# A two-layer CIN on eight cores: the first loads regrouped, the fold in two halves, half of chunk 0's turns loaded

### Which function is being tuned?

```python
# x: (1024, 32, 64) f32; w0: (128, 1024), w1: (128, 2048), biases of 128
hidden = x
for i, (w, b) in enumerate([(w0, b0), (w1, b1)]):
    z = einsum('bhd,bfd->bhfd', hidden, x).reshape(B, -1, 64)
    y = relu(einsum('bcd,oc->bod', z, w) + b[None, :, None])
    if i == 0: hidden, direct = y[:, :64], y[:, 64:]
    else:      direct = y
    finals.append(direct)
return concatenate(finals, axis=1).sum(-1)      # (1024, 192)
```

### What does the change do?

The arrays `x_base` and chunk 0's rows become one (`x_first`), and so do both layer 1 weight arrays, the square weights and the biases (`w_first`), read in two DMAs each; the first half of the weights is loaded ahead of x. The fold is done by halves. The threefold rows are dropped: chunks 0 and 1 take their squares from `x_row`, with square weights in a second order of fields, and the subtraction for these weights goes from VectorE to GpSimd. Only turns of groups 0 and 1 of chunk 0 are made on VectorE; groups 2 and 3 are loaded. A seventh dummy matmul is added, the zeros shrink to 128 columns, two of layer 2's weight quarters are rounded at other places, and `x_sq` and the last quarter are loaded behind the swap.

```diff
-ROUND_W2_AT, LOW_W2_AT = (3, 4, 8), (3, 7, 8)
+ROUND_W2_AT, LOW_W2_AT = (3, 5, 7), (3, 5, 7)
-WARM = 6
+WARM = 7
-        zeros = sb("zeros", [P, C])
+        zeros = sb("zeros", [P, SIZE])
...
+            def load_w1(i):
+                at = slice(W1_AT[i], FIRST_W if i else W1_AT[1])
+                sp.dma_start(raw_w1[:, at], w_first[:, at]).then_inc(s_w1[i], 16)
...
-            sp.dma_start(x_base[:, :], x_turn0).then_inc(s_base, 16)
+            load_w1(0)
+            sp.dma_start(x_base[:, :], x_first[:, 0:C]).then_inc(s_base, 16)
             load_row(0)
-            load_x_three(0)
-            sp.dma_start(raw_w1a[:, :, :], w1a).then_inc(s_w1, 16)
-            sp.dma_start(raw_w1b[:, :, :], w1b).then_inc(s_w1, 16)
-            sp.dma_start(raw_wsq[:, :], wsq).then_inc(s_wsq, 16)
-            sp.dma_start(biases[:, :], bias).then_inc(s_wsq, 16)
+            load_w1(1)
             load_row(1)
             load_rot(1, 0)
-            load_x_three(1)
             load_rot(1, 1)
             load_w2(0)
+            load_rot(0, 2)
             load_w2(1)
+            load_rot(0, 3)
+            load_row(2)
             load_w2(2)
-            load_row(2)
+            swap(0)
+            load_x_sq(0)
             load_w2(3)
-            load_x_sq(0)
-            swap(0)
...
                 if step.layer == 1 and step.chunk == 0:
-                    pe.wait_ge(s_folded, 1)
+                    pe.wait_ge(s_folded, step.k + 1)
...
             def square_alone(chunk):
-                act.wait_ge(s_three[chunk], 16)
-                act.activation(sq_parts[:, chunk % SQ_BUF, :], x_three[:, chunk, :], ACT.Square).then_inc(s_sq, 1)
+                act.wait_ge(s_row[chunk % XBUF], loaded(chunk))
+                row = x_row[:, chunk % XBUF, :]
+                act.activation(sq_parts[:, chunk % SQ_BUF, :], row[0:SQ_ROWS, :], ACT.Square).then_inc(s_sq, 1)
...
-            pool.wait_ge(s_w1, 32)
-            pool.tensor_tensor(folded_w1[:, :, :], raw_w1a[:, :, :], raw_w1b[:, :, :], ALU.add)\
-                .then_inc(s_folded, 1)
+            for i in range(2):
+                pool.wait_ge(s_w1[i], 16)
+                half = raw_w1[:, W1_AT[i]:W1_AT[i] + 2 * HALF_W1]
+                pool.tensor_tensor(folded_w1[:, i * PAIR:(i + 1) * PAIR, :].rearrange("p t o -> p (t o)"),
+                                   half[:, 0:HALF_W1], half[:, HALF_W1:2 * HALF_W1], ALU.add).then_inc(s_folded, 1)
             low_square(0)
+            pool.wait_ge(s_folded, 2)
+            pool.wait_ge(s_sql, 1)
+            pool.wait_ge(s_wqhigh, 1)
+            low = slice(2 * QUAD, 3 * QUAD)
+            wq_low = wq[low, :, :].rearrange("p s o -> p (s o)")
+            pool.tensor_tensor(wq_low, raw_w1[low, SQ_AT:BIAS_AT], wq_low.bitcast(F32), ALU.subtract).then_inc(s_wqlow, 1)
...
             product(STEPS[1])
-            dve.wait_ge(s_w1high, 2)
-            low = slice(2 * QUAD, 3 * QUAD)
-            dve.tensor_tensor(wq[low, :], raw_wsq[low, :], wq[low, :].bitcast(F32),
-                              ALU.subtract).then_inc(s_w1low, 1)
-            turn(2)
             for step in STEPS[T1 // PAIR:]:
-                if step.n == 3 * T1 // PAIR:
-                    turn(3)
```

More of the change, by code:

```diff
@@ L42 @@
 GROUPS = NROT // PAIR
+TURNED = 2
 ROW_STEP, ROT_STEP = 4, 8
@@ L78 @@
 LOW_LAG = {DVE: LOW_LAG_DVE, POOL: LOW_LAG_POOL}
-WARM = 6
+WARM = 7
+HALF_W1 = PAIR * SIZE
+W1_AT = (0, 2 * HALF_W1)
+SQ_AT, BIAS_AT = 4 * HALF_W1, 4 * HALF_W1 + 2 * SIZE
+FIRST_W = BIAS_AT + 2
 class Step:
@@ L162, in wait, with build @@
         eng.wait_ge(sem, value)
-def build(nc, x_rots, x_rows, x_own, x_thrice, x_turn0, w1a, w1b, wsq, w2, bias, out_direct, out_top):
+def build(nc, x_rots, x_rows, x_own, x_first, w_first, w2, out_direct, out_top):
     with ExitStack() as ctx:
@@ L184, in build @@
         x_sq, sq = sb("x_sq", [P, C]), sb("sq", [P, C])
-        x_three = sb("x_three", [SQ_ROWS, SQ_ALONE, C])
         sq_high, sq_low = sb("sq_high", [P, SQ_BUF, C], F32R), sb("sq_low", [P, SQ_BUF, C], F32R)
@@ L194, in build @@
         sum_top = sb("sum_top", [P, CORE_BATCH])
-        raw_w1a, raw_w1b = sb("raw_w1a", [P, T1, SIZE]), sb("raw_w1b", [P, T1, SIZE])
+        raw_w1 = sb("raw_w1", [P, FIRST_W])
         folded_w1 = sb("folded_w1", [P, T1, SIZE])
         w1h, w1l = sb("w1h", [P, T1, SIZE], F32R), sb("w1l", [P, T1, SIZE], F32R)
-        raw_wsq, wq = sb("raw_wsq", [SQ_ROWS, SIZE]), sb("wq", [SQ_ROWS, SIZE], F32R)
+        wq = sb("wq", [SQ_ROWS, 2, SIZE], F32R)
         raw_w2 = sb("raw_w2", [P, T2, SIZE])
         w2h, w2l = sb("w2h", [P, T2, SIZE], F32R), sb("w2l", [P, T2, SIZE], F32R)
-        biases = sb("biases", [P, 2])
-        zeros = sb("zeros", [P, C])
+        zeros = sb("zeros", [P, SIZE])
         y1, y2 = ps("y1", [P, C]), ps("y2", [P, Y2BUF, C])
@@ L210, in build @@
         s_zeros = sem("s_zeros")
-        s_w1 = sem("s_w1")
-        s_wsq = sem("s_wsq")
+        s_w1 = [sem(f"s_w1_{i}") for i in range(2)]
         s_w2 = [sem(f"s_w2_{i}") for i in range(4)]
@@ L216, in build @@
         s_w1low = sem("s_w1low")
+        s_wqhigh = sem("s_wqhigh")
+        s_wqlow = sem("s_wqlow")
         s_w2high = sem("s_w2high")
@@ L231, in build @@
         s_x_sq = sem("s_x_sq")
-        s_three = [sem(f"s_three{b}") for b in range(SQ_ALONE)]
         s_sq_high = sem("s_sq_high")
@@ L254, in loaded, with rots_loaded, bias_of @@
             return 16 * (chunk // XBUF + 1)
-        def rots_loaded(chunk):
-            return 16 * (chunk // XBUF + (chunk % XBUF > 0))
+        def rots_loaded(chunk, g):
+            turned = chunk % XBUF == 0 and g < TURNED
+            return 16 * (chunk // XBUF + (not turned))
         def slot(step):
             return step.n % RING
+        def bias_of(layer, rows):
+            at = BIAS_AT + layer - 1
+            return raw_w1[rows, at:at + 1]
         def group_chunks(g):
@@ L296, in load_row @@
             def load_row(chunk):
-                sp.dma_start(x_row[:, chunk % XBUF, :], x_rows[bass.ds(chunk * P, P), :])\
-                  .then_inc(s_row[chunk % XBUF], 16)
+                row = x_rows[bass.ds(chunk * P, P), :] if chunk else x_first[:, C:2 * C]
+                sp.dma_start(x_row[:, chunk % XBUF, :], row).then_inc(s_row[chunk % XBUF], 16)
+            def load_w1(i):
+                at = slice(W1_AT[i], FIRST_W if i else W1_AT[1])
+                sp.dma_start(raw_w1[:, at], w_first[:, at]).then_inc(s_w1[i], 16)
             def load_rot(chunk, g):
@@ L302, in load_rot @@
                 sp.dma_start(to, x_rots[bass.ds((chunk * GROUPS + g) * P, P), :]).then_inc(s_rot[chunk % XBUF][g], 16)
-            def load_x_three(chunk):
-                sp.dma_start(x_three[:, chunk, :], x_thrice[bass.ds(chunk * SQ_ROWS, SQ_ROWS), :])\
-                  .then_inc(s_three[chunk], 16)
             def load_x_sq(g):
@@ L367, in _ @@
                     sp.wait_ge(s_row_ps, step.chunk + 1)
+                    if step.chunk < SQ_ALONE:
+                        sp.wait_ge(s_sq, 2 * (step.chunk + 1))
                     load_row(ahead)
@@ L415, in high_part @@
                 if step.layer == 1 and step.chunk == 0:
-                    pe.wait_ge(s_folded, 1)
+                    pe.wait_ge(s_folded, step.k + 1)
+                if step.layer == 1 and step.kind != NATIVE:
+                    pe.wait_ge(s_w1high, 1)
+                    pe.wait_ge(s_w1low, 1)
                 if step.kind == NATIVE:
@@ L450, in squares @@
                 if chunk == 0:
-                    pe.wait_ge(s_w1high, 2)
-                    pe.wait_ge(s_w1low, 2)
+                    pe.wait_ge(s_wqhigh, 1)
+                    pe.wait_ge(s_wqlow, 1)
                 if chunk < SQ_ALONE:
@@ L458, in squares @@
                     pe.wait_ge(s_sq_parts[chunk % SQ_BUF], parts_moved(chunk))
-                pe.matmul(sums_of_first(chunk), wq[:, :], sq_parts[:, chunk % SQ_BUF, :], start=False, stop=True,
+                pe.matmul(sums_of_first(chunk), wq[:, int(chunk >= SQ_ALONE), :], sq_parts[:, chunk % SQ_BUF, :], start=False, stop=True,
                           skip_group_check=True).then_inc(s_sqmm, 1)
             pe.wait_ge(s_zeros, 1)
+            none = zeros[:, :]
+            nothing = bass.AP(none.tensor, none.offset, [none.ap[0], [0, C // SIZE], [1, SIZE]])
             for _ in range(WARM):
-                pe.matmul(y2[:, Y2BUF - 1, :], zeros[:, 0:SIZE], zeros[:, :], start=True, stop=True)
+                pe.matmul(y2[:, Y2BUF - 1, :], zeros[:, :], nothing, start=True, stop=True)
             for step in STEPS:
@@ L505, in relu_hidden @@
                 else:
-                    act.wait_ge(s_wsq, 32)
+                    act.wait_ge(s_w1[1], 16)
                 for half in range(2):
                     act.activation(hidden_ps[half * HID:(half + 1) * HID, :], y[0:HID, :],
-                                   ACT.Relu, bias=biases[0:HID, 0:1]).then_inc(s_hidden_ps, 1)
```

(57 more changed lines are left out.)

### Where does the old version spend its time?

The page is one execution under the profiler, slowest core; times in us unless marked ns, Lnnn a source line. Parts: engine busy times, 40 slices in busy tenths (PEclk is TensorE's granted clock), DMA queues, the critical chain, the costliest instruction groups (busy, mean ns, idle before and its releaser), DMA issues.

```text
span 279.9 us, 3371 instructions; the slowest of 8 cores (262.7 to 279.9 us)
## 1 busy us (share of the span) xinstructions
PE 270.2 (97%) x908; PEld 186.1 (67%) x908; DVE 232.8 (83%) x225; ACT 228.6 (82%) x492; POOL 225.8 (81%) x106
## 2 busy tenths in 40 slices
PE   8889999999999999999999999999999999999995
PEld 3335667777767778587577877767677767676672
DVE  4699998888779498896868978889899898899770
ACT  3398969879696896978869698798999898997970
POOL 1539797969869789597987959699798989998991
PEclk9988888888888888888888888999999999999999
DMA  6879997838357382592837647276665646200100
GB/s 167 278 219 239 324 304 204 271 86 220 129 142 265 47 257 101 141 280 67 231 127 189 216 125 237 70 192 206 177 223 148 221 138 227 58 10 20 26 0 9
DMA packets 18084, 46.13 MB, mean 165 GB/s; under 512 B 3184, under 2 KB 3408, under 8 KB 18064
## 3 DMA queue, kind: packets, MB, share of 16 engines
q1 hardware_dynamic: 18064, 45.90, 56.1%
HBM read 38.85 MB, written 0.10 MB: 139 GB/s over the span
## 4 chain that ended last, share of the span: by engine, by line
PE 75%; ACT 8%; DMA 6%; issue 4%; DVE 2%; SPq 2%; POOL 0%; ACTq 0%; DVEq 0%
PE y L432 35%; PE y L422 20%; PE y L443 18%; ACT zh L490 4%; DMA x_rot<-x_rots 4%; DMA sq_parts<-sq_high 3%; ACT direct L522 1%; DVE z L707 1%; PE y L459 1%; ACT hidden L513 1%; ACT top L542 1%; DVE x_rot L715 0%; POOL sq_low L633 0%; DVE zl L285 0%; SPq L323 0%
## 5 line engine op out<-in xcount | busy, mean ns | idle before, releaser
L285 POOL TENSOR_TENSOR zl<-z,zh 128x1024 fp32r<-128x1024 f32 x89 | 210.3, 2392 | 34.4 <-ACT zh L490 34.3
L490 ACT ACTIVATE zh<-z 128x1024 fp32r<-128x1024 f32 x89 | 94.7, 1070 | 9.7 <-DVE z L707 9.0
L432 PE MATMUL y<-zh,w2h 128*128 128x512 f32 x184 | 88.5, 481 | 1.7 <-ACT zh L490 1.7
L432 PE MATMUL y<-zh,w2l 128*128 128x512 f32 x184 | 76.3, 415 | 0.0
L422 PE MATMUL y<-z,raw_w 128*128 128x512 f32 x144 | 75.9, 654 | 0.0
L707 DVE TENSOR_TENSOR z<-swapped_ps,x_rot 128x1024 f32<-128x1024 f32 x57 | 67.4, 1213 | 7.2 <-PE y L422 7.2
L707 DVE TENSOR_TENSOR z<-hidden_ps,x_rot 128x1024 f32<-128x1024 f32 x53 | 63.1, 1214 | 1.4 <-PE y L422 1.2
L443 PE MATMUL y<-zl,w2h 128*128 128x512 f32 x184 | 59.6, 424 | 0.3 <-DVE zl L285 0.3
L432 PEld LDWEIGHTS y<-zh,w2h 128*128 128x128 f32 x184 | 37.7, 205 | 19.2 <-issue 7.8
L285 DVE TENSOR_TENSOR zl<-z_ps,zh 128x1024 fp32r<-128x1024 f32 x31 | 37.7, 1217 | 14.6 <-ACT zh L490 14.2
L432 PEld LDWEIGHTS y<-zh,w2l 128*128 128x128 f32 x184 | 37.8, 205 | 13.4 <-issue 6.9
(11 more groups left out here) (39 smaller groups left out, 177.8 us busy)
## 6 DMA issues: line engine op xcount, KB each, us to landing
x_rot<-x_rots SPq DMA_DIRECT2D x60, 512.0 KB, 7.0
x_row<-x_rows SPq DMA_DIRECT2D x16, 256.0 KB, 8.1
swapped<-hidden SPq DMA_DIRECT2D x32, 64.0 KB, 2.0
swapped<-hidden SPq DMA_DIRECT2D x16, 128.0 KB, 2.4
sq_parts<-sq_high SPq DMA_DIRECT2D x28, 64.0 KB, 3.1
raw_w<-w SPq DMA_DIRECT2D x4, 256.0 KB, 8.2
sq_parts<-sq_low SPq DMA_DIRECT2D x14, 64.0 KB, 3.4
x_sq<-x_own SPq DMA_DIRECT2D x3, 256.0 KB, 5.3
```

The source lines that it names most:

```text
L285: eng.tensor_tensor(zl[:, slot(step), :], from_z, zh[:, slot(step), :].bitcast(F32), ALU.subtract).then_inc(s_low[step.kind], 1)
L432: mm = pe.matmul(y, w[:, step.k * PAIR + j, :], zh[:, slot(step), j * C:(j + 1) * C], start=step.first() and j == 0 and w is wh, stop=Fals ...
L490: act.activation(zh[:, slot(step), :], from_z, ACT.Copy).then_inc(s_high, 1)
```

### How fast was the old version?

| | |
|---|---|
| time, median of 2 runs | 281.76 us (281.56 to 281.96) |
| the profiled execution: its time, its span | 281.66 us, 279.9 us |
| spans of the 8 cores | 263.0, 262.7, 279.9, 278.6, 278.8, 279.7, 278.9, 279.6 us |
| mean granted clock | 0.999, 0.998, then 0.891 to 0.893 on the six longer cores |
| busy, slowest core | PE 270.2 us (97%), DVE 232.8, ACT 228.6, POOL 225.8 |
| chain that ended last | PE 75%, ACT 8%, DMA 6%, issue 4% |

### Faster or slower?

New time over old: 0.963, so faster.

The change made the kernel faster: 273.04 us (median of 11 runs, 270.71 to 298.81) against 283.13 us (10 runs, 281.55 to 284.09). The ratio is 0.963, 95% interval 0.959 to 0.968. In 4 of the changed kernel's 12 executions the clock of some cores fell as it does before, and these took 287.8 to 298.8 us; the ratio leaves them out.

A forecast was written before the change was run, and what follows sets the result against it. TensorE was taken to bound the kernel after about 20 us; 281.8 - 1.5 (start) + 1.5 + 1.3 (wait for the squares) gave 283.1 us. The prediction was 282.8 us, between 279.0 and 285.5.

The forecast's parts named there:

- TensorE bounds the kernel, at 97% busy: After about 20 us TensorE is busy 97% of the span, so whatever it idles or saves carries to the end.
- The sum: Whole kernel: 281.8 - 1.5 for the start + 1.5 + 1.3 for the squares' wait = 283.1 us.
- First real matmul at 9.4 us, 0.7 us earlier: Kernel start: dummy matmuls, no longer the fold, decide; first real matmul moves from 10.09 to about 9.4 us.
- The dense stretch enters 1.5 us earlier: Chunk 1's products wait only for their turns, landing at about 13.8 instead of 15.3 us; TensorE's dense stretch starts 1.5 us earlier.
- Chunk 2's squares land at about 42 us, and TensorE waits: Chunk 2's squares, which TensorE awaited 0.51 us at 39.60, land at about 42 us, 1.3 to 2.5 us later.
- the bytes added to the queue: Ahead of chunk 2's squares: 0.74 MB more in the one queue, 2.5 us at 292 GB/s.
- Cost of that wait, 1.3 us net: At chunk 2's squares TensorE arrives 1.5 us earlier and leaves about 1.3 us later than before.
- The other side: 279.8 us if the squares' move isn't held up: Chunk 2's squares not delayed by added bytes: 1.5 us of start and 0.5 us of wait won; no separate chance given.

### Why was the prediction wrong?

The forecast was 282.8 us, no change by 2%; measured were 273.04 us and 3.7% less. **The main cause of the outcome is TensorE's granted clock.** In the kernel before it falls to 0.81 at 14 to 15 us on six of eight cores and stays there for some 160 us. The two cores of the same execution that kept 1.00 took 262.7 and 263.0 us, the slowest of the others 279.9: the fall costs 17.2 us. In the changed kernel it doesn't happen in 8 of 12 executions. What the change costs where the clock doesn't fall is 7.0 us by the slowest core after against the fastest before (269.7 against 262.7). By the times it is 5.8 us: on another chip, where the kernel before mostly kept its clock, it took 267.26 us, against 273.04. And where the clock falls in the changed kernel too, it is the slower one: 287.8 to 288.2 us in three executions and 298.8 in a fourth, against 281.6 to 284.1. So "faster" here means that the fall comes less often, and nothing else of the change saves time that shows.

**What of the change does it.** One wait is enough: the kernel before with one wait of TensorE between chunk 0's two layer 1 steps and nothing else took 267.16 us beside 283.4. It divides the first real matmuls by 0.66 us and shortens the gap behind them from 1.15 to 0.28 us; which of the two counts isn't shown. In the changed kernel the fold by halves together with the late x makes both too (a gap of 0.24 to 0.68 us on seven of eight cores, none between the chunks). The seventh dummy matmul, put into the kernel before alone, leaves the time as it was (282.99 us) and only moves the fall from 14 to 15 us to 19.5 to 20.2. Taking the dummy or the loaded turns back out of the changed kernel doesn't bring the fall back (273.4 and 272.09 us), nor does loading x first (270.17 us), although six cores then have their first matmuls whole. So the added wait suffices, but isn't the only way, and which feature of the first 15 us sets the fall off isn't settled; in the changed kernel it is rarer and not gone. It also depends on the chip, or on its state at the time: on a third one the kernel before kept its clock in 16 of 19 runs.

The Trainium skill, page "TensorE: Matmul & The Clock Gate", section "Seeing it yourself", describes a peak-current limiter that takes a die to 13/16 (81.2%) of the clock once three of its cores run dense matmuls, and holds it while the load lasts. The level agrees with the 0.81 here. Other parts do not: cores 0 and 1 kept 1.00 while 2 and 3 of their die had 0.81, the fall ended at 174 us under an unchanged load, and all eight cores of the changed kernel ran dense matmuls for over 200 us at 1.00. The measurement decides.

Point by point:

- *TensorE bounds the kernel, at 97% busy.* Right, but the step that failed is what was made of it. The sum started from 281.8 us as if the clock of 0.81, which stood in the very row that gave it the DMA rate of 292 GB/s, were a constant of the chip, although two cores ran at 1.00 and took 263 us. A change of the clock was put at nothing, without a reason, and it was the largest term: 17.2 us.
- *First real matmul at 9.4 us, 0.7 us earlier.* Mis-sized: the median of the cores went from 10.0 to 9.8 us. The dummies no longer decide; the first product does. With 0.26 MB of weights ahead of them, x's base and rows land late: on the slowest core the first turn started at 6.13 us instead of 3.46, the copy of the rows at 8.41 instead of 4.08.
- *The dense stretch enters 1.5 us earlier.* Mis-sized: layer 2's first matmul came 0.5 us earlier in the median (19.6 to 19.05), and against the two cores before that ran at the full clock (19.2) hardly at all. The gap ahead of chunk 1 is gone, but layer 2 then waits 1.04 to 1.21 us for the rounded part from ScalarE on all eight cores, against 0 to 0.42 before. That wait wasn't in the forecast.
- *Chunk 2's squares land at about 42 us, and TensorE waits.* The wait was there: 42.2 us and 4.98 us of wait on the slowest core, in the median of the cores 40.4 and 3.1 us, about the 3.3 us that the forecast comes to with the 0.5 us of before. The reason given, the bytes added to the queue, does not hold. With the 1.02 MB of turns taken out again the wait was as long (median 3.5 us against 3.1). By the traces the queue then idles between 15 and 20 us (DMA share 0.38 against 0.74 before) while SyncE waits to issue the swap, behind which the squares' input and the last weight quarter (0.52 MB) now stand too. That reason is read from the traces; it wasn't run alone.
- *Cost of that wait, 1.3 us net.* Too small. Against core 1 of before, at the full clock, chunk 2's squares come 4.05 us later (38.17 to 42.22), and the rest takes 3.0 us longer (224.5 to 227.5). Behind a wait of 5 us the clock was at 0.50 until 46 us, and four native matmul records took 3.50 us instead of 1.88. Up to the next chunk's squares that makes 1.2 us. The other 1.8 us is spread over the rest of the span and stands on core 4 after too, which never left the full clock (226.4 us from these squares to its end); no run shows where it comes from. The direction forecast holds at equal clock: the change alone costs, it doesn't gain.
- *The other side: 279.8 us if the squares' move isn't held up.* It was held up. The time ended on that side, far beyond it, by the clock, which wasn't named.

### What carries over to other kernels?

Look at the granted clock of every core before summing anything: where cores of one execution differ by 6% in span and by 11% in mean clock, the clock is a term of its own, and here one wait that made a gap of 0.66 us at the start flipped it. Then compare kernels at equal clock, core with core, and keep the two effects apart; here they have opposite signs. And look at what stands behind a wait in a queue of loads: with 1.02 MB taken off the queue ahead of the squares they came no earlier (median wait 3.5 us against 3.1), since, as the traces suggest, their input stood behind SyncE's wait.

### What did the runs show of the hardware?

- TensorE's clock has a third level beside 1.2 and 2.4 GHz: 0.81 of the full clock, for about 160 us (on core 2 before from 14.8 to 174.2 us), ending under full load. It struck cores in pairs (0 and 1, 2 and 3, 4 and 5, 6 and 7): in the seven runs of the kernel before on one chip between two and four pairs showed a mean of 0.89. It isn't always 160 us: one execution of the changed kernel had a mean of 0.81 on a pair (297.0 us), and one of the kernel before 0.82 on two (295.8 us), which is nearly their whole span.
- 160 us at 0.81 cost 17.2 us. Estimated from the clock alone, 160 x 0.19, it would be 30 us, so part of that time did not go by the clock.
- One added wait of TensorE, which makes a gap of 0.66 us at 11.6 us and shortens the next one to 0.28 us, decided whether it came: 0 of 4 runs with it, 7 of 7 without, on one chip.
- The same kernel had it in 14 of 14 runs on two chips and in 3 of 19 on a third, 283 against 267 us. Whether it is the chip or its state at the time isn't shown.
- In the changed kernel the clock went to 0.50 on the five cores that waited 3.1 to 5.0 us for the squares, and stayed there after the work had resumed: until 46 us on the slowest core, whose matmuls began again at 42.2. That cost it 1.2 us.
